# A softplus correction moved from ScalarE and GpSimd to VectorE, and the last W_out chunk taken bank by bank, in a fused two-layer kernel

## The edit

Softplus: ScalarE's `ww = ww - 1` and GpSimd's `ee = ww - ee` go, VectorE gets one operation for both, as a step `dt_e` of its own ahead of `dt_c`. `wout:3` runs over output tiles outside and over the two halves of its chunk inside, and tells of its first two tiles by a semaphore of their own; `out` adds these two before it waits for the rest; `store` goes as two transfers of half the size. The `neg1` memset goes. The tables of all engines are new from end to end (about 400 lines of the diff), with the same steps in another order; one pair of lines of them is shown.

```diff
 # VECTOR_ORDER, start of the scan of block 0; the four other parts and the three other tables are rewritten likewise
-    xsum0++ var1 gu:2+ conv:0 conv:1 conv:2 conv:3 rms gu:3+ gu:4+ dt_c:0 dt_c:1 g:0 gu:5+ sc:0 sc:1 gu:6+ sc:2
+    xsum0++ conv:0 conv:1 conv:2 conv:3 gu:3+ gu:4+ gu:5+ rms g:0 dt_e:0 dt_c:0 gu:6+ dt_e:1 gu:7+ dt_c:1 gu:8+
...
 # tensor
                 elif s == "wout":
...
-                    for k in range(2):
-                        for mt in range(KH):
-                            m = mm(out_tile(mt, tb), w[:, k, mt * P:(mt + 1) * P], z[:, 2 * i + k, 0:tb], False,
-                                   i == 3 and k == 1)
-                    m.then_inc(s_wo, 1)
+                    if i < 3:
+                        for k in range(2):
+                            for mt in range(KH):
+                                m = mm(out_tile(mt, tb), w[:, k, mt * P:(mt + 1) * P], z[:, 2 * i + k, 0:tb], False, False)
+                        m.then_inc(s_wo, 1)
+                    else:
+
+                        for mt in range(KH):
+                            for k in range(2):
+                                m = mm(out_tile(mt, tb), w[:, k, mt * P:(mt + 1) * P], z[:, 2 * i + k, 0:tb], False, k == 1)
+                            if mt == 1:
+                                m.then_inc(s_wl, 1)
+                        m.then_inc(s_wo, 1)
 # vector
+                elif s == "dt_e":
+
+                    dve.wait_ge(s_w, NP * c + i + 1)
+                    V.scalar_tensor_tensor(ee[:, :, 0:tb], ww[:, :, 0:tb], 1.0, ee[:, :, 0:tb], ALU.subtract,
+                                           ALU.subtract).then_inc(s_ec, 1)
                 elif s == "dt_c":
...
-                    dve.wait_ge(s_ln, 2 * at + 1)
+                    dve.wait_ge(s_ln, at + 1)
...
                 elif s == "out":
-                    dve.wait_ge(s_wo, 4 * c + 4)
                     for mt in range(KH):
+                        if mt < 2:
+                            dve.wait_ge(s_wl, c + 1)
+                        else:
+                            dve.wait_ge(s_wo, 4 * c + 4)
 # scalar
                 elif s == "store":
-                    act.wait_ge(s_out, KH * c + KH)
-                    act.dma_start(outT[:, :, T0[c]:T0[c] + tb], xx[:, c % 4, :, 0:tb]).then_inc(s_store, 16)
+                    for k in (0, 2):
+                        act.wait_ge(s_out, KH * c + k + 2)
+                        act.dma_start(outT[:, k:k + 2, T0[c]:T0[c] + tb], xx[:, c % 4, k:k + 2, 0:tb]).then_inc(s_store, 16)
...
                     A(gs[:, :, 0:tb], ww[:, :, 0:tb], ACT.Ln).then_inc(s_ln, 1)
-                    act.wait_ge(s_ln, 2 * at + 1)
-                    act.wait_ge(s_setup_dve, 5)
-                    A(ww[:, :, 0:tb], ww[:, :, 0:tb], ACT.Identity, bias=neg1[:, :]).then_inc(s_ln, 1)
 # gpsimd
                 elif s == "dt_c":
                     at, jj = NP * c + i, slice(2 * i, 2 * i + 2)
-                    pool.wait_ge(s_ln, 2 * at + 2)
-                    TT(ee[:, :, 0:tb], ww[:, :, 0:tb], ee[:, :, 0:tb], ALU.subtract).then_inc(s_ec, 1)
                     pool.wait_ge(s_ec, at + 1)
```

More of the change, by code:

```diff
@@ L85 @@
[L85 to L89, removed]
@@ L121 @@
-    ya:51 tp:54/3 tp:55/0 ya:53 tp:56/0 tp:57/2 tp:58/3 tp:59/0 ya:55 ya:57 ya:59 tp:60/0 tp:61/2 tp:62/3
-    tp:63/2 ya:61 yt:2/0 ya:63 wout:2 wout:3
+    down:4+ gu:6+/1 down:5+ gu:7+/1 down:6+ gu:8+/1 down:7+ gu:9+/1 down:8+ tay:2+ var0++ down:9+ tay:3+
+    gu:0++/0 mean1+/1 router++/2 updelta++/0 lora++/2 var1+ experts++ gu:1++/3 gu:2++/0 winx:0+/1 winx:1+/0
+    winx:2+/1
+    """,
+    """
+    mean0++/0 winx:3/2 gu:3+/3 gu:4+/1 gu:5+/2 base+ tay:0+ tay:1+ tay:2+ tay:3+ down:0+ down:1+ wx/3 down:2+
@@ new lines @@
+    rms down:3+ g:0/1 ct/2 dx:0/3 dx:1/1 down:4+ gu:6+/2 down:5+ gu:7+/2 gu:8+/3 gu:9+/1 down:6+ down:7+ g:1/1
+    dx:2/2 dx:3/3 var0++ down:8+ down:9+ tp:0/1 loraout+ base++ tp:1/0 tp:2/1 router++/2 tp:3/0 tp:4/1 tp:5/0
+    tp:6/1 updelta++/2 tp:7/0 tp:8/1 lora++/3 experts++ tp:9/0 mean1+/1 gu:0++/0 tay:0++ var1+ tp:10/2 tp:11/0
+    g:2/3 tp:12/0 down:0++ winx:0+/0 winx:1+/1 winx:2+/0 winx:3+/1 tp:13/2 tp:14/3 tay:1++ tp:15/2 tp:16/3
+    tay:2++ tp:17/2 tp:18/3 tay:3++ tp:19/2 tp:20/3 loraout++ tp:21/2 tp:22/3 tp:23/2 tp:24/0 tp:25/3 tp:26/2
@@ new lines @@
+    g:3/0 tp:27/2 tp:28/3 tp:29/0 gu:1++/2 tp:30/0 tp:31/3 gu:2++/1 yt:0/0 yt:1/2 tp:32/3 tp:33/0 gu:3++/2
+    tp:34/1 tp:35/3 tp:36/0 tp:37/1 gu:4++/3 gu:5++/0 tp:38/1 tp:39/2 down:1++ tp:40/1 tp:41/2 down:2++ tp:42/1
+    tp:43/2 gu:6++/3 tp:44/1 tp:45/2 wx+/0 down:3++ tp:46/1 rms+ tp:47/2 down:4++ gu:7++/1 ct+/0 tp:48/2
+    down:5++ dx:0+/0 dx:1+/1 down:6++ tp:49/2 tp:50/3 down:7++ tp:51/2 tp:52/3 tp:53/2 tp:54/3 tp:55/2 tp:56/3
+    tp:57/0 gu:8++/2 tp:58/0 tp:59/3 gu:9++/2 down:8++ tp:60/0
@@ new lines @@
+    """,
+    """
+    mean0++/1 g:0/0 tp:61-/2 var0++ tp:62-/0 tp:63-/2 yt:2-/0 g:1/3 yt:3-/0 dx:2/1 dx:3/2 down:9+ tp:0/0 tp:1/3
+    ffn1- tp:2/0 tp:3/3 wout:0- mean1+/0 tp:4/1 tp:5/3 wout:1- tp:6/1 tp:7/3 wout:2- tp:8/1 tp:9/2 var1+
+    router++/3 wout:3- updelta++/1 winx:0+/0 tp:10/2 tp:11/3 tp:12/0 tp:13/1 winx:1+/2 lora++/0 tp:14/1 tp:15/3
+    experts++ winx:2+/2 base++ loraout++ tp:16/0 tp:17/1 tp:18/2 tp:19/3 winx:3+/0 tp:20/1 tp:21/2 g:2/3 tp:22/1
+    tp:23/2 tay:0++ g:3/0 tp:24/1 tp:25/2 gu:0++/3 tp:26/0 tp:27/1 gu:1++/2 tp:28/0 tp:29/1 gu:2++/3 tp:30/0
@@ new lines @@
+    tp:31/1 gu:3++/2 yt:0/0 yt:1/1 tp:32/3 tay:1++ tp:33/0 tp:34/1 tp:35/3 down:0++ wx+/0 tp:36/1 tp:37/2
+    tp:38/3 rms+ tay:2++ tp:39/1 gu:4++/2 ct+/0 tp:40/1 tp:41/3 dx:0+/0 down:1++ tp:42/1 tp:43/3 tay:3++ tp:44/1
+    tp:45/3 down:2++ dx:1+/1 down:3++ tp:46/0 tp:47/2 gu:5++/3 tp:48/0 tp:49/2 gu:6++/3 tp:50/0 tp:51/2 down:4++
+    down:5++ gu:7++/0 tp:52/1 tp:53/2 tp:54/3 tp:55/1 gu:8++/2 tp:56/0 tp:57/1 gu:9++/3 g:0+/0 tp:58/1 tp:59/2
+    down:6++ tp:60/0 tp:61/1 down:7++ tp:62/0
+    """,
@@ new lines @@
+    """
+    tp:63-/1 g:1/2 yt:2-/0 dx:2/1 yt:3-/3 tp:0/0 down:8+ dx:3/2 tp:1/3 down:9+ tp:2/0 tp:3/3 ffn1- mean1+/0
+    tp:4/1 tp:5/3 wout:0- tp:6/1 tp:7/3 var1+ tp:8/1 tp:9/3 wout:1- tp:10/1 tp:11/2 winx:0+/0 winx:1+/1
+    winx:2+/0 winx:3+/1 tp:12/2 tp:13/3 wout:2- tp:14/2 tp:15/3 wout:3- tp:16/2 tp:17/3 tp:18/2 tp:19/3 tp:20/2
+    tp:21/3 g:2/0 tp:22/2 tp:23/3 tp:24/0 tp:25/2 g:3/0 tp:26/2 tp:27/3 tp:28/0 tp:29/1 g:0+/0 tp:30/1 tp:31/2
+    yt:0/1 yt:1/2 g:1+/1 tp:32/0 tp:33/2 tp:34/3 tp:35/1 g:2+/0 wx+/2 tp:36/1 tp:37/3 rms+ tp:38/1 tp:39/3
@@ new lines @@
+    tp:40/1 tp:41/3 ct+/2 tp:42/1 dx:0+/2 tp:43/3 tp:44/1 tp:45/3 tp:46/1 tp:47/3 dx:1+/2 tp:48/1 tp:49/3
+    tp:50/1 tp:51/3 dx:2+/1 tp:52/2 tp:53/3 tp:54/2 tp:55/3 tp:56/2 tp:57/3 tp:58/2 tp:59/3 tp:60/2 tp:61/3
+    dx:3+/1
+    """,
+    """
+    tp:62-/2 tp:63-/3 yt:2-/2 yt:3-/3 tp:0/2 tp:1/3 ffn1- tp:2/0 tp:3/1 tp:4/2 yo:1/3 tp:5/1 ya:3 tp:6/0 tp:7/1
+    tp:8/2 ya:5 tp:9/1 ya:7 wout:0- ya:9 tp:10/0 tp:11/1 tp:12/2 wout:1- tp:13/0 tp:14/1 tp:15/2 ya:11 ya:13
+    tp:16/0 tp:17/1 tp:18/2 ya:15 tp:19/0 ya:17 tp:20/1 tp:21/0 ya:19 wout:2- tp:22/0 tp:23/1 tp:24/2 ya:21
@@ new lines @@
+    wout:3- tp:25/0 tp:26/1 tp:27/2 ya:23 ffn1 tp:28/0 tp:29/1 tp:30/2 ya:25 ya:27 tp:31/0 ya:29 g:3/1 yt:0/0
+    tp:32/2 ya:31 tp:33/2 tp:34/0 tp:35/1 tp:36/3 tp:37/2 tp:38/0 tp:39/1 yo:3/3 wout:0 tp:40/0 tp:41/2 wout:1
+    tp:42/0 ya:35 ya:37 tp:43/0 tp:44/1 ya:39 tp:45/2 ya:41 tp:46/1 tp:47/0 ya:43 tp:48/2 ya:45 tp:49/1 tp:50/0
+    ya:47 tp:51/2 ya:49 tp:52/0 tp:53/1 ya:51 ya:53 tp:54/0 tp:55/1 ya:55 tp:56/0 tp:57/1 ya:57 tp:58/0 tp:59/1
+    ya:59 tp:60/0 tp:61/1 ya:61 tp:62/0 tp:63/1 yt:2/0 ya:63 wout:2 wout:3
@@ L147 @@
[L147 to L151, removed]
@@ L159 @@
-    st:20 sc:26 sc:27 st:21 st:22 sc:28 sc:29 out- st:23 st:24 sc:30 st:25 st:26 sc:31 st:27 st:28 sc:32 st:29
-    st:30 sc:33 st:31 fin:0 sc:34 sc:35 fin:1 g:2 sc:36 st:34 sc:37 g:3 sc:38 sc:39 sc:40 st:35 st:36 st:37
-    sc:41 sc:42 g:0+ st:38 st:39 st:40 st:41 sc:43 sc:44 sc:45 sc:46 sc:47 st:42 st:43 g:1+ rms+ st:44 st:45
-    st:46 sc:48 sc:49 st:47 sc:50 st:48 st:49 dt_c:0+ sc:51 sc:52 sc:53 st:50 st:51 sc:54 st:52 st:53 sc:55
-    dt_c:1+ sc:56 st:54 sc:57 st:55 st:56 sc:58 st:57 sc:59 sc:60 st:58 sc:61 st:59 sc:62 st:60 st:61 sc:63
@@ L164 @@
-    st:62 st:63 dt_c:2+ fin:2
-    """,
-    """
-    sc:0 fin:3- sc:1 sc:2 sc:3 g:2 sc:4 sc:5 sc:6 dt_c:3 sc:7 sc:8 st:2 st:4 sc:9 sc:10 sc:11 sc:12 st:6 sc:13
-    st:8 sc:14 sc:15 sc:16 st:10 sc:17 st:12 sc:18 sc:19 sc:20 sc:21 st:14 sc:22 st:16 sc:23 sc:24 sc:25 st:18
-    out- st:20 sc:26 st:22 sc:27 sc:28 sc:29 sc:30 sc:31 st:24 sc:32 st:26 sc:33 st:28 sc:34 st:30 sc:35 sc:36
-    fin:0 sc:37 sc:38 fin:1 st:34 sc:39 st:36 sc:40 st:38 sc:41 sc:42 sc:43 sc:44 sc:45 sc:46 st:40 sc:47 st:42
-    sc:48 st:44 sc:49 st:46 sc:50 st:48 sc:51 sc:52 sc:53 sc:54 st:50 g:3 sc:55 st:52 sc:56 st:54 sc:57 sc:58
@@ L172 @@
-    sc:59 st:56 sc:60 st:58 sc:61 sc:62 sc:63 st:60 st:62 fin:2 fin:3 out
```

(120 more changed lines are left out.)

117 lines of the change are left out of this document (17 added, 100 removed).

## The program it belongs to

```python
# layer 0: x + local Taylor attention + gated FFN (1248 wide) + base linear + sparsemax-routed LoRA
xn = _layernorm(x)
x = x + _L0_attn_ref(xn, ...) + _L0_ffn_ref(xn, ...)
# layer 1
xn = _layernorm(x)
def _L1_attn_ref(...):                       # D_IN = 1024, N = 16 states
    x, gate = split(hidden_states @ W_in.T)
    x = silu(causal_conv4(x))
    ts, Bm, Cm = rms(x @ W_x.T)              # 32, 16, 16 columns
    dt = softplus(ts @ W_dt.T + b_dt)
    state_t = state_{t-1} * exp(dt_t * A) + (dt_t * u_t) * B_t
    y_t = sum_n state_t[:, n] * C_t[n]
    y = (y + x * D) * silu(gate)
    return y @ W_out.T
x = x + _L1_attn_ref(xn, ...) + xn @ w.T + b + (xn @ lora_a @ lora_b) * 2
```

## Where the time went without the edit

| what | value |
|---|---|
| median of 3 runs | 792.68 us (790.41 to 793.86) |
| the profiled execution's own time, and its span | 794.33 us, 792.5 us |
| mean granted TensorE clock | 0.976 |
| TensorE busy | 740.3 us (93%) |
| VectorE busy | 581.9 us (73%) |
| ScalarE busy | 527.6 us (67%) |
| GpSimd busy | 519.7 us (66%) |
| HBM | 86.91 MB read, 2.16 MB written |

### Profiler output for the unedited kernel

The page is one execution under the profiler, slowest core; times in us unless marked ns, Lnnn a source line. Parts: engine busy times, 40 slices in busy tenths (PEclk is TensorE's granted clock), DMA queues, the critical chain, the costliest instruction groups (busy, mean ns, idle before and its releaser), DMA issues. The chain is left out here.

```text
span 792.5 us, 12977 instructions
## 1 busy us (share of the span) xinstructions
PE 740.3 (93%) x3956; PEld 645.8 (81%) x3956; DVE 581.9 (73%) x784; ACT 527.6 (67%) x1320; POOL 519.7 (66%) x343
## 2 busy tenths in 40 slices
...
GB/s 272 105 161 185 121 152 141 159 213 121 187 106 120 143 124 28 227 67 120 83 144 147 121 94 213 107 151 24 134 27 81 94 146 28 27 86 50 1 2 27
DMA packets 35902, 89.92 MB, mean 113 GB/s; under 512 B 4530, under 2 KB 9962, under 8 KB 35834
## 3 DMA queue, kind: packets, MB, share of 16 engines
...
HBM read 86.91 MB, written 2.16 MB: 112 GB/s over the span
## 5 line engine op out<-in xcount | busy, mean ns | idle before, releaser
L1356 POOL TENSOR_TENSOR bu<-du,Bb 128x1020 f32<-128x1020 f32 (+1 forms) x128 | 300.7, 2361 | 61.2 <-DVE hs L1019 60.6
L1019 DVE TENSOR_TENSOR_SCAN hs<-dA,bu 128x512 f32<-128x512 f32 x256 | 301.4, 1209 | 16.9 <-ACT dA L1229 9.2
L1229 ACT ACTIVATE dA<-dt,negA 128x255 f32<-128x255 f32 x512 | 219.9, 464 | 57.5 <-DVE hs L1019 53.2
L617 PE MATMUL fr<-xn,ring 128*128 128x256 f32 x992 | 222.0, 380 | 0.8 <-DVE h L956 0.8
L617 PEld LDWEIGHTS fr<-xn,ring 128*128 128x128 f32 x992 | 186.5, 190 | 26.0 <-DVE h L956 1.2
L1035 DVE SCALAR_TENSOR_TENSOR yacc<-fr,ct,yacc 128x512 f32<-128x512 f32 x210 | 147.8, 739 | 36.7 <-PE fr L620 36.2
L620 PE MATMUL fr<-cst,hs 128*128 128x128 f32 x1024 | 143.1, 283 | 25.1 <-DVE hs L1019 13.4
L620 PEld LDWEIGHTS fr<-cst,hs 128*128 128x128 f32 x1024 | 121.6, 146 | 43.6 <-issue 17.7
L1284 POOL TENSOR_TENSOR h<-h,sig 128x256 f32<-128x256 f32 x40 | 28.9, 730 | 130.7 <-ACT sig L1073 130.7
L617 PE MATMUL acc<-h,down_sb 128*128 128x256 f32 x320 | 74.7, 379 | 0.1
L617 PEld LDWEIGHTS acc<-h,down_sb 128*128 128x128 f32 x320 | 59.2, 190 | 7.5 <-issue 0.3
...
## 6 DMA issues: line engine op xcount, KB each, us to landing
...
```

Source lines behind the costliest of these rows:

```text
L617: return nc.tensor.matmul(out, w, x, start=start, stop=stop, skip_group_check=True)
L1019: V.tensor_tensor_scan(hs[:, K % NHS, cols], dA[p % 2][:, :], bu[:, K % NBU, cols], 0.0, ALU.mult, ALU.add).then_inc(s_scan, 1)
L1229: m = A(dA[p % 2][:, d * tb + 1:(d + 1) * tb], dt[:, j, 1:tb], ACT.Exp, scale=negA[:, j, n:n + 1])
L1356: TT(b, du[:, jg * JG:(jg + 1) * JG, lo:tb], Bb[:, n:n + 1, lo:tb].to_broadcast([P, JG, tb - lo]), ALU.mult).then_inc(s_bu, 1)
```

## A guess before measuring

TensorE was taken to set the pace up to 600 us, and GpSimd to be fullest from 600 to 700 us. Gains of 4 + 1 + 0.5 + 1.2 = 6.7 us gave 786.0 us, between 777 and 794 us.

## Timing with the edit

New time over old: 1.0325, so slower.

The changed kernel takes 818.61 us (median of 5 runs, 814.57 to 822.26) against 793.71 us of the kernel before in the same series: a ratio of 1.0325, with a 95% interval of 1.0289 to 1.0361. It is about 25 us slower. Its profiled execution took 814.57 us, the fastest of the five, with a span of 812.8 us.

What follows compares the result with a forecast made beforehand.

Steps and rivals of the forecast that it cites:

- Elsewhere TensorE is full: Outside the 600 to 700 us stretch and the end: TensorE is full, so relief of GpSimd and ScalarE brings about 0.5 us.
- its largest unknown: The rewritten order of all tables, which may shift TensorE's fill work into or out of the gap after 600 us; no size.
- The gap from 600 to 700 us: Block 3 prepares its step size and starts its scans: GpSimd busy 92.5 of 100 us, TensorE idle 22.7 us.
- The softplus edit gains 4 us: In block 3, 600 to 700 us: about 5.1 us off GpSimd, 2.7 us onto VectorE, which has room; 4 us gained.
- The bound of 10.8 us: VectorE's 16 new softplus operations over the kernel take 10.8 us at most, from a nearest row of 676 ns with PSUM.
- TensorE's clock stays up, 1 us: Block 3's stretch after 600 us: TensorE's granted clock, 0.81 of full in 620 to 700 us, stays up more; 1 us gained.
- The end gains 1.2 us: Kernel end: two of four additions move under the last matmuls, half the store starts sooner, last transfer halves; 1.2 us gained.
- The way to the other side: VectorE limits the scans, new order opens TensorE gaps before 600 us: 798.7 us; slower by over 0.5% has chance 0.13.

## Afterwards

### Why the prediction was wrong

The forecast was 786.0 us, 1% faster; the kernel became 3.25% slower, 818.6 us. **The main cause is the new order of all steps, which the title leaves out, and not the operations that the change moves.** The old code on the new tables took 816.6 us against 792.0 us of the kernel before beside it; all the new code on the old tables took 795.0 us. So the order costs some 22 to 25 us, and the edits of the code 3 to 4 us on the old tables and nothing clear of the intervals on the new ones.

*"Elsewhere TensorE is full, and the relief of two other engines brings about 0.5 us."* This step failed. It took a full TensorE before 600 us for a limit that the new tables wouldn't touch. The prediction did call the rewritten order its largest unknown, but looked for it in the gap after 600 us and gave it no term. Two losses are seen ahead of that gap. First, TensorE didn't stay full: from 200 to 360 us it idled 11.8 us against 1.9 before. Second, where it was as full as before (98% from 360 to 600 us, 97% before), it did other work: 360 matmuls that turn scanned states in place of 392, with 10.7 us less of scans on VectorE in the same 240 us. In the changed kernel this was in part work that it was behind with, by 47 matmuls at 360 us. But with the old order kept until block 1's scans begin it wasn't behind in such work, and still did only 352 turning matmuls. When TensorE's other work had run out, past 600 us, more scans were left: VectorE was 97% busy from 620 to 700 us while TensorE idled 27.3 of 80 us.

*The gap from 600 to 700 us is "where the softplus change acts on the end".* For the main loss, the gap is where it is seen, not where it is made. With the old order kept until block 3's scans begin, and the new one only for the last block, the kernel took 798.2 us; with the new order from block 1's scans on, 809.6 us. So 11 to 13 us are made between about 350 and 650 us, under a full TensorE. The new order only up to block 1's scans took 811.6 us, so that the early part costs by itself too. Its first 200 us alone, in which the first scan starts 16.6 us late because W_x's product stands behind 40 more matmul records of the Taylor terms and behind FFN work, cost 11 us, a stall at the seam included. The early and the later part, each alone, cost 13.5 and 13.9 us (each with a seam between the two orders), both together 22 us.

*The softplus edit gains 4 us, with 10.8 us on VectorE "at most".* Wrong in sign and in size. Alone on the old tables, with the new operation put directly ahead of the one that follows it, it took the kernel from 791.8 to 797.5 us. The bound of 10.8 us came from an operation of the same size that reads one operand from PSUM. The new one reads two from SBUF: its median is the same (689 ns), but where it starts while GpSimd makes bu it takes up to 2.24 us, until that one is done, and the 16 took 17.3 us in this run and 14.1 us in the changed kernel. The Trainium skill, page "SBUF — State Buffer", section "SBUF: two separate sides", says that VectorE and GpSimd share one pair of SBUF ports as an exclusive lock, and that a VectorE operation with two SBUF inputs takes part in it against a GpSimd operation that reads SBUF; the trace agrees, with 2.04 us for an operation that began beside a bu and ended 0.54 us after it. The 20.5 us taken from GpSimd didn't come back as time either: with the edit alone GpSimd waited 34.5 us for VectorE's step ahead of its own, where it had idled 21.4 us ahead of its two steps before. How much of the 6 us each of these makes is not shown.

*TensorE's clock stays up, 1 us.* In the changed kernel it fell further: 0.77 of full from 620 to 700 us, where it had been 0.81, in a stretch in which TensorE also idled 27.3 us in place of 17.0. The whole kernel has 7.0 us more of TensorE's busy time for the same matmuls. This goes with the order: the old code on the new tables has 748.5 us of it, the softplus edit alone on the old tables 740.2 us, as much as before (740.3), so that the forecast 1 us isn't seen there either.

*The end gains 1.2 us.* The mechanism was right and the size too small, and in the changed kernel the clock ate up nearly all of it. In the kernel that goes by the new order for 200 us and then by the old, whose last 32 matmuls ran at full clock, it was 10.69 us from the first of them to the end of the span, 1.88 us less than the 12.57 us before. In the changed kernel those 32 matmuls took 8.86 us instead of 7.17 us, at a granted clock of 0.77 over the first 7.5 us, and the end gained 0.18 us. By whole executions the edit of the end gave 2.5 us on the old tables, which isn't clear of the intervals.

*The way to the other side, 798.7 us.* It named VectorE and gaps opened by the new order, but priced only the moved operations, two thirds of 10.8 us less the end's gain, 6.0 us in all. For the edits of the code that is not far off (3 to 4 us on the old tables); the new order's 22 us or more had no term. The diff of the tables shows at least the late first scan: in the old one W_x's product comes after the first Taylor chunk, in the new one after all four and two chunks of the FFN's second product.

What stays open: which of the four tables holds the scans back between 350 and 650 us. In the kernels that go by the new order in this part there are 347 to 360 turning matmuls between 360 and 600 us, in place of 392. But there are 363 as well where the new order ends at block 1's scans, the tables were changed together, and no run changes TensorE's alone.
